# Gamma, beta and residual of the closing normalisation moved from VectorE to GpSimd

### Which function is being tuned?

```python
def _L0_ffn_ref(x, gate_w, gate_b, w1, b1, w2, b2, gamma, beta):
    ...
    moe = jnp.sum(topk_w[..., None] * sel, axis=2)
    y = x + moe
    mu = jnp.mean(y, axis=-1, keepdims=True)
    var = jnp.var(y, axis=-1, keepdims=True)
    return (y - mu) / jnp.sqrt(var + EPS) * gamma + beta
...
h = h + _L0_attn_ref(_layernorm(h, axis=-1), ...)
h = h + _L0_ffn_ref(_layernorm(h, axis=-1), ...)
```

### What does the change do?

GpSimd forms the residual plus beta (`base`) in the place of the tile in h_all as soon as `back` has written hb, one pass before it is needed. VectorE's tail ends with the product by the inverse deviation, now written to the first 512 values of zprod (`tail_now`). GpSimd multiplies that by gamma and adds the base (`tail_end`); the store and the next write of zprod wait for this addition.

```diff
@@ -108,7 +108,7 @@
 
 
 STEPS = dict(setup=20 + RSQRT + ROWS + 8, encode=9 + RSQRT, front=4, stats0=stat_steps(FIRST_STATS), stats1=stat_steps(NT - FIRST_STATS), mix=6, dots=2, elu=5, rkprep=2, rksum=4, rdots=15,
-             back=NORM + 2, gates=19, init=2, delta=14, rdelta=13, rec0=74, rec1=74, tail=NORM + 5)
+             back=NORM + 2, gates=19, init=2, delta=14, rdelta=13, rec0=74, rec1=74, tail=NORM + 2)
 
 
 def is_first(t):
@@ -287,6 +287,7 @@
         gram_rows = nc.dram_tensor("gram_rows", (GRAMS, ROWS, HALF_GRAMS, H * SLOTS), F32, kind="Internal").ap()
         hb = sb("hb", [P, ROWS, D])
         ysb = gx[0]
+        tail_now = zprod[:].rearrange("p h s d -> p (h s d)")[:, 0:ROWS * D].rearrange("p (b d) -> p b d", b=ROWS)
         g_rows = nc.dram_tensor("g_rows", (E * ROWS, P), F32, kind="Internal").ap()
 
 
@@ -367,6 +368,9 @@
         gram_copied = sem("gram_copied")
         gram_moved = sem("gram_moved")
         raw_loaded = sem("raw_loaded")
+        base_ready = sem("base_ready")
+        tail_scaled = sem("tail_scaled")
+        tail_added = sem("tail_added")
         out_stored = sem("out_stored")
 
         block = ctx.enter_context(nc.Block())
@@ -466,7 +470,7 @@
 
             def store(t):
 
-                sp.wait_ge(v_did["tail"], t * STEPS["tail"] + STEPS["tail"])
+                sp.wait_ge(tail_added, t + 1)
                 sp.dma_start(out[:, bass.ds(t * P, P), :].rearrange("b p d -> p b d"), of_tile(t)).then_inc(out_stored, 16)
 
             move_grams(0)
@@ -498,12 +502,36 @@
                         pool.wait_ge(l1_done, t * E + (e - 1))
                     pool.tensor_tensor(gx[e % 2][:], xT[:], gb[slot][:, e % CHUNK, :], ALU.mult).then_inc(gx_ready, 1)
 
+            def base(t):
+
+                pool.wait_ge(v_did["back"], t * STEPS["back"] + 1)
+                pool.tensor_tensor(of_tile(t), hb[:], gamb[:, 1, :].unsqueeze(1).broadcast_to([P, ROWS, D]), ALU.add
+                                   ).then_inc(base_ready, 1)
+
+            def tail_end(t):
+
+                done(pool, "tail", t + 1)
+                pool.tensor_tensor(tail_now, tail_now, gamb[:, 0, :].unsqueeze(1).broadcast_to([P, ROWS, D]), ALU.mult
+                                   ).then_inc(tail_scaled, 1)
+                pool.wait_ge(tail_scaled, t + 1)
+                pool.wait_ge(base_ready, t + 1)
+                pool.tensor_tensor(of_tile(t), of_tile(t), tail_now, ALU.add).then_inc(tail_added, 1)
+
+            pool.wait_ge(loaded, 16 * N_LOADS)
+            base(0)
             gate_inputs(0)
             with pool.Fori(1, NT - 2) as t:
+                tail_end(t - 1)
+                base(t)
                 gate_inputs(t)
 
+            tail_end(NT - 3)
+            base(NT - 2)
             gate_inputs(NT - 2)
+            tail_end(NT - 2)
+            base(NT - 1)
             gate_inputs(NT - 1)
+            tail_end(NT - 1)
 
 
         @block.vector
@@ -864,6 +892,8 @@
                     m = i + 1
 
                     wait(dve, z_summed[half], t * ROWS + i)
+                    if i == 0:
+                        wait(dve, tail_added, t - 1)
                     a.did(V.tensor_tensor(zprod[:, hh, 0:m, :],
                                           dots[:, hh, 0:m, ROWS + i].unsqueeze(3).broadcast_to([P, HH, m, DH]),
                                           u[:, hh, 0:m, :], ALU.mult))
@@ -924,6 +954,7 @@
 
                 a = stage("back", t)
                 dve.wait_ge(vec_full, t * 2 + 1)
+                wait(dve, base_ready, t)
                 a.did(V.tensor_tensor(hb[:], of_tile(t), vec_ps[:].rearrange("p (b d) -> p b d", b=ROWS), ALU.add))
                 yield
                 a.settle()
@@ -994,16 +1025,7 @@
                 yield
                 a.settle()
                 yield from norm(a, cen[:])
-                a.did(V.tensor_tensor(sqr[:], cen[:], over_d(st[:, 3]), ALU.mult))
-                yield
-                a.settle()
-                a.did(V.tensor_tensor(sqr[:], sqr[:], gamb[:, 0, :].unsqueeze(1).broadcast_to([P, ROWS, D]), ALU.mult))
-                yield
-                a.settle()
-                a.did(V.tensor_tensor(sqr[:], sqr[:], gamb[:, 1, :].unsqueeze(1).broadcast_to([P, ROWS, D]), ALU.add))
-                yield
-                a.settle()
-                a.did(V.tensor_tensor(of_tile(t), sqr[:], hb[:], ALU.add))
+                a.did(V.tensor_tensor(tail_now, cen[:], over_d(st[:, 3]), ALU.mult))
                 a.close()
 
             def iteration(t):
```

### Where does the old version spend its time?

One profiled execution on the slowest core, in us unless ns is written; L12 is line 12 of the kernel. 1 busy time (PEld: TensorE's weight loads), 2 busy tenths in 40 slices (PEclk: granted clock), 3 DMA queues, 4 the chain that ended last, 5 costly groups with the idle time before them and its releaser, 6 DMA issues. The chain is left out here.

```text
span 2688.0 us, 41824 instructions
## 1 busy us (share of the span) xinstructions
PE 1859.4 (69%) x13746; PEld 1128.0 (42%) x13746; DVE 2280.1 (85%) x4671; ACT 899.9 (33%) x1920; POOL 388.5 (14%) x261
## 2 busy tenths in 40 slices
PE   1783376868677685858585877868685868677665
PEld 1461163444435261625344352626253443536251
DVE  0478697999899999989898989999998989999981
ACT  0342222424233333333343433333333423343212
POOL 0000001203030302021120303020211203030303
PEclk9895586979889797979798997979797979989887
DMA  3000001112020202011110202020211111020202
GB/s 77 0 0 5 12 17 33 40 26 54 16 66 20 64 22 64 21 44 36 31 46 22 61 18 65 21 64 22 54 31 33 40 30 53 17 66 19 68 1 72
DMA packets 101055, 97.26 MB, mean 36 GB/s; under 512 B 38878, under 2 KB 67839, under 8 KB 100609
## 3 DMA queue, kind: packets, MB, share of 16 engines
q1 hardware_dynamic: 100834, 94.33, 13.4%
HBM read 80.64 MB, written 13.63 MB: 35 GB/s over the span
## 5 line engine op out<-in xcount | busy, mean ns | idle before, releaser
L499 POOL TENSOR_TENSOR gx<-xT,gb 128x512 f32<-128x512 f32 x256 | 387.8, 1517 | 2280.2 <-DMA gb<-g_rows 1705.1
L1274 PE MATMUL h_ps<-prod,ident 128*128 128x128 f32 x2304 | 304.0, 289 | 165.0 <-DVE prod L906 164.0
L1319 PE MATMUL l_pair<-gx,w 64*128 64x512 f32 x1024 | 320.5, 701 | 111.2 <-POOL gx L499 59.6
L1530 ACT ACTIVATE hT<-l_pair 128x1024 f32<-128x1024 f32 x256 | 263.9, 1031 | 292.7 <-PE l_pair L1319 292.5
L1274 PEld LDWEIGHTS h_ps<-prod,ident 128*128 128x128 f32 x2304 | 279.6, 199 | 191.8 <-DVE prod L906 189.2
L1274 PE MATMUL h_ps<-zprod,ident 128*128 128x128 f32 x2304 | 292.2, 281 | 27.4 <-DVE zprod L867 26.4
L1274 PEld LDWEIGHTS h_ps<-zprod,ident 128*128 128x128 f32 x2304 | 268.1, 192 | 78.4 <-issue 42.2
L1333 PE MATMUL y_ps<-hT,w 128*64 128x512 f32 x1024 | 295.9, 658 | 0.1
L887 DVE TENSOR_TENSOR prod<-rk,eh 128x384 f32<-128x384 f32 (+6 forms) x224 | 253.7, 1174 | 36.5 <-ACT eh L1574 36.5
L1147 PE MATMUL ring_ps<-slowT,oT 64*128 64x256 f32 (+1 forms) x768 | 188.3, 459 | 47.6 <-ACT v L1452 18.9
L867 DVE TENSOR_TENSOR zprod<-dots,u 128x128 f32<-128x128 f32 (+7 forms) x256 | 198.3, 816 | 6.5 <-PE h_ps L1274 3.5
(11 more groups left out here) (203 smaller groups left out, 2799.3 us busy)
## 6 DMA issues: line engine op xcount, KB each, us to landing
gb<-g_rows SPq DMA_DIRECT2D x256, 256.0 KB, 3.9
gram_rows<-exT SPq DMA_DIRECT2D x512, 16.0 KB, 1.8
raw<-gram_rows SPq DMA_DIRECT2D x128, 64.0 KB, 2.2
out_h<-h_all SPq DMA_DIRECT2D x16, 256.0 KB, 2.8
kqT<-in_dft SPq DMA_DIRECT2D x1, 1536.0 KB
w<-in_L_ffn_w SPq DMA_DIRECT2D x3, 512.0 KB
g_rows<-gT SPq DMA_DIRECT2D x16, 64.0 KB, 1.5
prod<-in_phase SPq DMA_DIRECT2D x1, 873.0 KB
```

What stands on the lines that cost most here:

```text
L499: pool.tensor_tensor(gx[e % 2][:], xT[:], gb[slot][:, e % CHUNK, :], ALU.mult).then_inc(gx_ready, 1)
L1274: mm = T_.matmul(h_ps[half][:, 0:HH * DH], ident[:], src[:, half * HH:(half + 1) * HH, j, :], start=(j == 0 and not last), stop=(j == m - ...
L1319: mm = T_.matmul(l1_ps[a], w1[rows, e, :], gx[e % 2][rows, :], start=True, stop=True)
L1530: S.activation(hT[e % 2][:], l1_pair[:], ACT.Relu).then_inc(hT_ready, 1)
```

### What were the times without the change?

| what | value |
|---|---|
| time, median of 3 runs | 2690.21 us (2685.1 to 2701.37) |
| profiled execution | 2689.77 us, span 2688.0 us |
| VectorE (DVE) busy | 2280.1 us, 85% |
| TensorE (PE) busy | 1859.4 us, 69% |
| ScalarE (ACT) busy | 899.9 us, 33% |
| GpSimd (POOL) busy | 388.5 us, 14%, 261 instructions |

### What happened to the run time?

Change in run time: +0.59%.

The changed kernel takes 2705.4 us (median of 15 runs, 2691.29 to 2720.31), the kernel before 2690.21 us (15 runs, 2679.37 to 2701.37): a ratio of 1.0059, 95% interval 1.0037 to 1.0081. It is slower by about 15 us, 0.59%. The profiled execution took 2703.34 us with a span of 2701.5 us.

A forecast was written before the change was run, and what follows sets the result against it. VectorE, 85% busy, was taken to bound the loop. Per tile 2.50 us saved less 2.4 us of stalls left 0.1 us, under 2 us in all; with some tiles escaping stalls, a 4 us gain: 2686 us, range 2667 to 2704.

The forecast's parts named there:

- What the removed operations were worth: VectorE's closing normalisation: removing gamma, beta and residual saves 2.50 us per tile, 40 us over 16 tiles.
- What GpSimd takes back: VectorE's stage after the tail: about two thirds of 3.8 us of GpSimd work, 2.4 us per tile, returns as stalls.
- The reduction that the forecast took as its example: A VectorE reduction of 768 elements inside a GpSimd product takes 0.95 us, claimed not to be held up.
- The end: Final tile: swaps about 2.2 us of VectorE for 2.5 us of GpSimd, counted as nothing.
- so VectorE can go on at once; all of the 2.50 us lies on the path: Tail to the next addition into hb: its matmul ended at 1005.60 us, so the full 2.50 us per tile counts.
- The strongest case to the other side: Full GpSimd stalls plus handover, 4.3 against 2.5 us per tile: near 2719 us; slower by over 1% had chance 0.08.

### Why was the prediction wrong?

The forecast was a gain of 4 us and a range up to 2704 us; the kernel took 2705.4 us and lost 0.59%. The main cause is that TensorE's granted clock falls to 1.2 GHz earlier in some passes of the changed loop, so that TensorE's projections of the recurrent layer (of rk and of the keys) run at half speed and VectorE waits for the gate product behind them. In the profiled execution the stretch from the end of xf, the normalised input of the experts, to the end of the gates took 18.5 to 18.9 us in five of 14 passes (the slow ones), where it takes 14.9 us otherwise, and in sum 17.0 us more than before; the whole span grew by 13.5 us.

Point by point:

- What the removed operations were worth. Forecast 2.50 us in a tile. Measured 2.55 us in an undisturbed pass: with the three operations left out everywhere, it needs 17.75 us from the start of the tail (the closing normalisation) to xf instead of 20.30 us. The size was right.
- What GpSimd takes back. Forecast 2.4 us in a tile, as two thirds of 3.8 us (which would be 2.5 us, the whole saving). Measured 2.07 us (19.82 us in the changed kernel against 17.75 us without GpSimd's operations), by three held operations of VectorE. The mechanism was right, the size was 0.3 us too high: an undisturbed pass gains 0.48 us, not 0.1 us. The reduction that the forecast took as its example had begun 0.17 us ahead of GpSimd's product, so it shows nothing by itself; that reductions are not held is right all the same, as one of 1280 elements that begins inside such a product takes 1.49 us, in 14 tiles of the kernel before, and 1.49 us in the tile that has no product there.
- The end. Forecast nothing; the drain, from the last tail but one on, took 0.8 us more.
- What failed is the step "so VectorE can go on at once; all of the 2.50 us lies on the path". It was judged from one matmul, the output projection into vec_ps, that was done 4 us ahead in one undisturbed pass. In the five slow passes VectorE does not go on at once: its addition into hb waits 1.6 to 4.3 us for this very matmul, against 0.31 us in an undisturbed pass. The two stages further on also need TensorE and ScalarE: the rk and key projections, the copies of the keys, the exponential, the gate product. In an undisturbed pass they had slack (the exponential waits 2.50 us for VectorE); with the projections at 1.2 GHz they have none (in a slow pass the exponential begins 3.56 us after VectorE is ready, and VectorE waits 5.67 us for the gate product). The sum took their times as fixed and had no term for the clock.
- The strongest case to the other side, every operation of GpSimd stalling VectorE in full, has the sign right and the wrong cause. That the time stayed within 1% of the kernel before, to which the forecast gave 0.78, is luck as well: the loss of the clock, which it did not have, happens to be small.

That stalls by GpSimd are not the cause is shown best by the kernel before with one of VectorE's 0.69 us operations taken away and nothing given to GpSimd: 0.72% slower (0.45 to 1.00%), with five such passes again. That the clock carries the loss fits the runs of one kernel, too: the fastest run of the changed kernel (2691.29 us) had a mean granted clock of 0.848, the slowest (2720.31 us) 0.830. With small matmuls added in TensorE's idle stretches the changed kernel took 1.0012 of the kernel before (0.9997 to 1.0027), where in another comparison it took 1.0059 without them. It was still 8 us behind the kernel before with the same matmuls; three passes with an early fall remained that lost 3.5 us and more, against one of 2.7 us. So the added matmuls support the cause and do not settle how much of the 15 us it makes up.

What stays open is why a pass that is half a microsecond shorter meets the falls earlier, and which passes do. Shown is only that shortening VectorE's part, by 0.48, 0.84 or 2.55 us, with or without GpSimd, brings them in five or six of 14 passes of a profiled execution, and that the kernel before had one. In the shortened kernels each of these passes follows a short fall of the clock within 5 us of the tail's start, which 8 to 11 of their 14 passes have, and only 2 of 14 before.

### What carries over to other kernels?

What moving elementwise work from VectorE to GpSimd pays depends on what VectorE does next. Here its operations with two inputs in SBUF were held up (1.76 against 0.69 us), the one with an input in PSUM and the reductions were not, and 81% of the saving (2.07 of 2.55 us) came back as stalls. In a loop where TensorE's granted clock falls and rises in each pass, a small saving on the bounding engine is not added up from its own rows: see at which point of the pass the clock falls, and price the TensorE work next to that point, and what waits for it, at the lower clock too (the projections here: 2.09 instead of 1.14 us). A comparison of two such kernels needs the granted clock beside every time, and the sum by passes of the stretches that were not touched.

### What did the runs show of the hardware that was not expected?

- Taking one 0.69 us operation out of every pass made the kernel slower by 0.72%, though the stage it was in got shorter by 0.84 us (19.46 against 20.30 us).
- The mean granted clock of one and the same kernel varied from run to run, 0.830 to 0.848 in the changed one, and the time with it, by 29 us. The Trainium skill, TensorE: Matmul & The Clock Gate, section "What's actually happening", says that the number of matmuls that run at the low clock when a kernel starts varies from run to run of one kernel; these runs show such a variation over whole executions.
- SCALAR_TENSOR_TENSOR of VectorE with one full SBUF operand and a broadcast one is held by GpSimd as a product of two tiles is: 1.76 us against 0.69 us.
